# Group stage of an image-transformer layer with routed experts: query copies, the low input halves and the ranks on other engines or in other instructions

## The diff under test

Three things in the group stage. ScalarE writes the high halves of the keys ahead of those of the queries, and copies both halves of the last transposed queries; VectorE's `heads_t` goes. The subtraction for the low half of the shared expert's input moves from VectorE to GpSimd, at the head of its work of a group. The ranks compare three tiles in one instruction in place of one instruction for each tile.

```diff
--- before.py
+++ after.py
@@ -1308,7 +1308,7 @@
 
                 for u in range(GT):
                     act.wait_ge(s_qkn2, g * GT + (u + 1))
-                    for side, rows in enumerate((slice(0, 2), slice(0, 4, 2))):
+                    for side, rows in ((1, slice(0, 4, 2)), (0, slice(0, 2))):
                         heads = slice(side * H, side * H + H)
                         src = qkn2[:, u, heads, :][:, :, None, :].broadcast_to([T, H, 2, DH])
                         act.activation(stack2[:, u, heads, rows, :], src, ACT.Copy).then_inc(s_hi2, 1)
@@ -1336,8 +1336,10 @@
 
                 for u in range(GT):
                     act.wait_ge(s_st2_ps, g * (3 * GT) + (2 * GT + u + 1))
-                    act.activation(q_bd2[0:64, u, 2:6, 0, :], bank[2 * u][0:64, :].rearrange(
-                        "p (h s) -> p h s", h=4), ACT.Copy).then_inc(s_st2, 1)
+                    for e in range(2):
+                        own = slice(64 * e, 64 * e + 64)
+                        act.activation(q_bd2[own, u, 2:6, e, :], bank[2 * u][own, :].rearrange(
+                            "p (h s) -> p h s", h=4), ACT.Copy).then_inc((s_st2, s_q_bd2)[e], 1)
 
             def exponentials(g, n):
 
@@ -1580,7 +1582,7 @@
 
             def low_k(g):
                 for u in range(GT):
-                    pool.wait_ge(s_hi2, g * (2 * GT) + (2 * u + 2))
+                    pool.wait_ge(s_hi2, g * (2 * GT) + (2 * u + 1))
                     pool.tensor_tensor(stack2[:, u, H:2 * H, 1:4:2, :],
                                        qkn2[:, u, H:2 * H, :][:, :, None, :].broadcast_to([T, H, 2, DH]),
                                        stack2[:, u, H:2 * H, 0:4:2, :], ALU.subtract).then_inc(s_lo2_k, 1)
@@ -1596,6 +1598,13 @@
                         .then_inc(s_part_count, 1)
                 pool.wait_ge(s_part_count, g * GT + GT)
                 pool.sem_inc(s_counted, 1)
+
+            def input_low(g):
+                pool.wait_ge(s_x3_split, g * 2 + 1)
+                pool.tensor_tensor(x3_lo[:, :, :, :].rearrange("p h u s -> p (h u s)"),
+                                  x3_t[:, :, :, :].rearrange("p h u s -> p (h u s)"),
+                                  x3_hi[:, :, :, :].rearrange("p h u s -> p (h u s)"), ALU.subtract)\
+                    .then_inc(s_x3_split, 1)
 
             def dispatch(g):
 
@@ -1619,6 +1628,7 @@
             pool.wait_ge(s_pads_made, 2)
             low_k(1)
             for g in range(GROUPS):
+                input_low(g)
                 count(g)
                 if g + 2 < GROUPS:
                     low_k(g + 2)
@@ -1909,17 +1919,10 @@
 
             def low_q(g):
                 for u in range(GT):
-                    dve.wait_ge(s_hi2, g * (2 * GT) + (2 * u + 1))
+                    dve.wait_ge(s_hi2, g * (2 * GT) + (2 * u + 2))
                     dve.tensor_tensor(stack2[:, u, 0:H, 2:4, :],
                                       qkn2[:, u, 0:H, :][:, :, None, :].broadcast_to([T, H, 2, DH]),
                                       stack2[:, u, 0:H, 0:2, :], ALU.subtract).then_inc(s_lo2_q, 1)
-
-            def heads_t(g):
-
-                for u in range(GT):
-                    dve.wait_ge(s_st2_ps, g * (3 * GT) + (2 * GT + u + 1))
-                    dve.tensor_copy(q_bd2[64:128, u, 2:6, 1, :], bank[2 * u][64:128, :].rearrange(
-                        "p (h s) -> p h s", h=4)).then_inc(s_q_bd2, 1)
 
             def maxima(g):
 
@@ -1969,13 +1972,6 @@
                 layer_norms(payload[:, par, :, 1:1 + D], h2, None, s_x3n)
 
 
-            def input_low(g):
-                dve.wait_ge(s_x3_split, g * 2 + 1)
-                dve.tensor_tensor(x3_lo[:, :, :, :].rearrange("p h u s -> p (h u s)"),
-                                  x3_t[:, :, :, :].rearrange("p h u s -> p (h u s)"),
-                                  x3_hi[:, :, :, :].rearrange("p h u s -> p (h u s)"), ALU.subtract)\
-                    .then_inc(s_x3_split, 1)
-
             def spread(ap, n):
                 return ap[:, :, None].broadcast_to([T, GT, n])
 
@@ -1983,15 +1979,11 @@
 
                 cmp = g_cmp[:, :, 0:n * n].rearrange("p r (a c) -> p r a c", a=n)
                 eq = g_eq[:, :, 0:n * n].rearrange("p r (a c) -> p r a c", a=n)
-                for r in range(GT):
-                    other = values[:, r, :][:, None, :].broadcast_to([T, n, n])
-                    own = values[:, r, :][:, :, None].broadcast_to([T, n, n])
-                    dve.tensor_tensor(cmp[:, r, :, :], other, own, ALU.is_gt)
-                    last = dve.tensor_tensor(eq[:, r, :, :], other, own, ALU.is_equal)
-                link(last)
-                for r in range(GT):
-                    last = dve.tensor_tensor(eq[:, r, :, :], eq[:, r, :, :], tri, ALU.mult)
-                link(last)
+                other = values[:, :, None, :].broadcast_to([T, GT, n, n])
+                own = values[:, :, :, None].broadcast_to([T, GT, n, n])
+                dve.tensor_tensor(cmp, other, own, ALU.is_gt)
+                link(dve.tensor_tensor(eq, other, own, ALU.is_equal))
+                link(dve.tensor_tensor(eq, eq, tri[:, None, :, :].broadcast_to([T, GT, n, n]), ALU.mult))
                 link(dve.tensor_tensor(g_cmp[:, :, 0:n * n], g_cmp[:, :, 0:n * n], g_eq[:, :, 0:n * n], ALU.add))
                 link(dve.tensor_reduce(g_rank[:, :, 0:n], cmp, AX.X, ALU.add))
 
@@ -2092,10 +2084,8 @@
 
             def turn(i, par, loads, landed, first=False):
                 front = loads is not None
-                heads_t(i + 1)
                 maxima(i + 1)
                 if not first:
-                    input_low(i)
                     gate_logits(i)
                 if front:
                     rows(i + 2, par, loads)
@@ -2139,7 +2129,6 @@
             turn(GROUPS - 3, 0, GROUPS // 2 + 1, 96 * ((GROUPS - 3) // 2))
             turn(GROUPS - 2, 1, None, 96 * ((GROUPS - 1) // 2))
             last = GROUPS - 1
-            input_low(last)
             gate_logits(last)
             shared_product(last, range(GT))
             gate_probs(last)
```

## The computation

```python
# attention over the 64 images, 12 heads of 16
attn = einsum('nhld,nhmd->nhlm', _normalize(q), _normalize(k)) * exp(minimum(logit_scale, LOGIT_SCALE_MAX))
o = einsum('nhlm,nhmd->nhld', softmax(attn), v) * head_scale
h = h + o @ out_w.T + out_b
# router: softmax of eight scores, two of four groups kept, two of eight experts chosen
scores = softmax(x @ gate_w.T);  s = scores + gate_b
_, gidx = top_k(group_scores, 2);  s = where(keep, s, -inf);  _, idx = top_k(s, 2)
# shared expert
def shared_ffn(x, ...):
    h = (x @ Ws1 + Bs1) * (x @ Ws3 + Bs3)
    return swiglu(h) @ Ws2 + Bs2
```

## The kernel as it stood

| | |
|---|---|
| time, median of 3 runs | 3694.51 us (3689.23 to 3703.57) |
| the profiled execution's own time | 3694.71 us |
| its span | 3692.9 us |
| share of the span that each engine is busy | TensorE matmul 84%, VectorE 67%, ScalarE 53%, GpSimd 22% |
| the same between 2300 and 2573 us, inside the group stage | TensorE 226.60 of 273 us, VectorE 214.79, ScalarE 160.46, GpSimd 68.34 |
| granted TensorE clock there | 0.87 to 0.88 |
| from one group's lower-partition query copies to the next's, in the chain of waits | 2304.62, 2348.30, 2391.98 us |
| six high-half copies of one group on ScalarE (L1314), from 2337.19 us | 2.66 us |

### Profiler output for the unedited kernel

The page is one execution under the profiler, slowest core; times in us unless marked ns, Lnnn a source line. Parts: engine busy times, 40 slices in busy tenths (PEclk is TensorE's granted clock), DMA queues, the critical chain, the costliest instruction groups (busy, mean ns, idle before and its releaser), DMA issues.

```text
span 3692.9 us, 85387 instructions
## 1 busy us (share of the span) xinstructions
PE 3101.5 (84%) x28231; PEld 2632.6 (71%) x28232; DVE 2485.8 (67%) x8313; ACT 1962.9 (53%) x5023; POOL 829.9 (22%) x804
## 2 busy tenths in 40 slices
PE   6798998998988988986888888888888888598994
PEld 5677777777777777774667676776676776488884
DVE  4666666666666666664777777777777777566662
ACT  2455555555555555553555555555555555266663
POOL 1100000000000000001122222222222222277785
PEclk8999999999999999997988888888888888699997
DMA  2111011010110110100100111101000010266667
GB/s 68 44 33 33 25 33 30 27 33 26 32 33 25 33 33 25 33 20 11 37 27 27 32 27 33 28 27 27 27 27 27 27 27 27 60 104 102 100 103 151
DMA packets 138873, 151.47 MB, mean 41 GB/s; under 512 B 19633, under 2 KB 122049, under 8 KB 138472
## 3 DMA queue, kind: packets, MB, share of 16 engines
q1 hardware_dynamic: 96904, 107.12, 10.8%
q0 software_dynamic: 40608, 40.93, 7.1%
q10 hardware_dynamic: 1152, 0.80, 0.1%
HBM read 85.03 MB, written 73.47 MB: 43 GB/s over the span
## 4 chain that ended last, share of the span: by engine, by line
PE 52%; DVE 28%; issue 9%; ACT 7%; POOL 1%; DVEq 1%; SPq 1%; DMA 0%; POOLq 0%; ACTq 0%
PE bank L599 7%; PE bank L1107 6%; DVE row_max L1785 5%; PE bank L819 4%; PE bank L697 3%; PE bank L979 3%; PE bank L703 3%; PE bank L625 3%; ACT work_r L1199 2%; PE bank L879 2%; PE bank L1126 2%; DVE work_r L1913 2%; PE bank L884 2%; PE bank L686 2%; PE bank L822 2%
## 5 line engine op out<-in xcount | busy, mean ns | idle before, releaser
L1217 ACT ACTIVATE work<-bank 99x396 f32<-99x396 f32 x768 | 347.0, 502 | 540.5 <-PE bank L703 539.5
L1785 DVE TENSOR_REDUCE row_max<-bank 99x2 bf16<-99x396 f32 x768 | 401.2, 564 | 112.1 <-PE bank L686 107.1
L1547 POOL TENSOR_TENSOR work_r<-work,work_r 99x384 fp32r<-99x384 f32 x128 | 110.0, 876 | 1462.8 <-ACT work_r L1199 1462.8
L1642 POOL DMA_INDIRECT acc<-work x216 | 337.9, 1564 | 110.5 <-ACT work L1490 55.3
L697 PE MATMUL bank<-work_r 128*99 128x396 f32 x768 | 318.3, 414 | 39.6 <-DVE row_max L1785 29.7
L686 PE MATMUL bank<-work_r 128*99 128x198 f32 x1536 | 262.6, 280 | 88.1 <-DVE row_max L1785 82.2
L844 PE MATMUL bank<-ident_sb,work_r 128*128 128x128 f32 x1188 | 236.7, 375 | 117.0 <-POOL work_r L1584 117.0
L844 PEld LDWEIGHTS bank<-ident_sb,work_r 128*128 128x128 f32 x1188 | 205.3, 200 | 150.6 <-ACT work_r L1314 112.6
L703 PEld LDWEIGHTS bank<-neg_ident,row_max 99*99 99x99 bf16 x3072 | 266.3, 127 | 42.7
L1350 ACT ACTIVATE work<-bank 64x256 f32<-64x256 f32 x594 | 227.3, 383 | 109.2 <-PE bank L896 97.3
L599 PE MATMUL bank<-work 128*99 128x192 f32 x1536 | 282.4, 335 | 1.2 <-ACT work L1175 1.2
(11 more groups left out here) (239 smaller groups left out, 7626.0 us busy)
## 6 DMA issues: line engine op xcount, KB each, us to landing
work<-in_x SPq DMA_DIRECT2D x64, 588.0 KB
work<-slots SPq DMA_DIRECT2D x216, 97.0 KB
h_dram<-work SPq DMA_DIRECT2D x64, 148.5 KB
work<-h_dram SPq DMA_DIRECT2D x198, 48.0 KB, 2.2
acc<-work SPq DMA_DIRECT2D x198, 48.0 KB
out<-acc SPq DMA_DIRECT2D x4, 2376.0 KB, 20.4
acc<-work POOLq DMA_INDIRECT x216, 3.6
slots<-work,slot_i POOLq DMA_INDIRECT x198
```

The costliest lines, as they stand in the source:

```text
L1217: act.activation(probs[:, pair_slot(u, p), b, :], bank[4 + b][0:B, 0:2 * SEQ], ACT.Exp)\
L1642: pool.indirect_dma_start(acc[:, :], bass.IndirectOffsetOnAxis(ap=xs[:, r, b, ROW - 1:ROW].bitcast(U32), axis=0), y_x[:, r, b, :], None, c ...
L1785: dve.tensor_reduce(row_max[:, u, b, 2 * p:2 * p + 2], bank[2 + b][0:B, 0:2 * SEQ].rearrange("p (e s) -> p e s", e=2), AX.X, ALU.max).then ...
```

## Forecast, written ahead of the run

A ring over TensorE, ScalarE and VectorE of about 43.7 us bounds each turn. The gate 0.2 us earlier plus 0.1 to 0.2 us from VectorE, about 0.35 us in 33 turns, saves 11 us: 3683 us, range 3662 to 3702.

## Timing with the edit

Run time went up by 2.8%.

| | before | after |
|---|---|---|
| time, median | 3696.0 us (3689.23 to 3703.57, 4 runs) | 3797.06 us (3795.8 to 3799.88, 4 runs) |
| ratio after to before, 95% interval | | 1.0278 [1.026, 1.0295] |
| span of the profiled execution | 3692.9 us | 3794.4 us |

What follows compares the result with a forecast made beforehand.

Steps and rivals of the forecast that it cites:

- Keys first lets GpSimd start 0.44 us earlier, and with it the transposes: Group stage: with keys copied first, GpSimd's three subtractions, which pace the first transposes, start one ScalarE copy (0.44 us) earlier.
- Three more copies on ScalarE at 0.52 us each: Ahead of the expert rows' copies, ScalarE gains three query copies, 1.56 us a turn; its six end near 2349.8.
- The gate product 0.2 us earlier: After the expert rows' copies end at 2350.8, TensorE's gate product starts near 2350.9 in place of 2351.11.
- the ring of 43.7: Each of 33 group-stage turns is a ring over TensorE, ScalarE and VectorE of about 43.7 us.
- GpSimd has the input's low half ready in time: GpSimd's subtraction after its last scatter takes up to 2.6 us, done by 2354.3, before TensorE asks at 2355.4.
- VectorE's earlier end saves 0.1 to 0.2 us where the third shared product waits for it: In turns where the third shared product waits for VectorE, its earlier end saves some 0.1 to 0.2 us more.
- The ranks count as nothing: VectorE loses under 1 us in the ranks, counted as nothing because it waits for TensorE soon after.
- The way to slower, by ScalarE's 1.56 us ahead of the expert rows: Without earlier transposes, expert rows slip to 2351.3, GpSimd delays the shared product 0.8 us: 3720 us; slower by over 0.5%: 0.11.

## Looking back

### Why the prediction was wrong

Forecast were 3683 us and a small gain; the kernel took 3797 us, 2.8% longer. The main cause is a later start of TensorE's work in each turn, by 1.06 us, and a lower granted clock behind it, which costs another 1.95 us. The router's gate product starts 15.61 us after the unit queries in place of 14.55, and from there to the next unit queries the turn takes 31.77 us in place of 29.82: 3.01 us together, and 33 turns give 99 of the 101 us. When transposes that nobody reads were put into TensorE's three waits of a turn, both kernels took 27.5 us from the gate on and their clock was 0.92 to 0.93, against 0.87 before and 0.83 after; the changed kernel then took 3659 us and the old one 3637. So the 1.95 us are the clock. With the waits filled, 22.6 us of the 101 stay and not the 35 that 1.06 us make in 33 turns, since the added transposes put the old kernel's own gate product off by 0.39 us.

- **Keys first lets GpSimd start 0.44 us earlier, and with it the transposes.** The first half was right: GpSimd's three subtractions started 0.43 us and ended 0.46 us earlier. The step that failed is the second: VectorE's subtractions for the queries were left where they were in the sum. Behind GpSimd's start all three were held, 1.20 to 1.37 us each, where the first had taken 0.55; they ended 0.83 us later, and the residual, the slots and the expert rows behind them came 0.82 us later too. With the order alone changed, the old kernel took 3729 us in place of 3698. The Trainium skill, in "SBUF — State Buffer", section "SBUF: two separate sides", says that a VectorE instruction with two inputs in SBUF and a GpSimd instruction that reads SBUF contend for a shared pair of ports, which whichever starts first holds for its whole instruction, and that the other blocks. The trace agrees: each held subtraction of VectorE ended 0.41 to 0.42 us after one of GpSimd's.
- **Three more copies on ScalarE at 0.52 us each.** Too small: six copies took 3.67 us, 0.61 each, since copies that change the partition half each time don't overlap, where three of one half took 1.56. They began 0.2 us later in the turn than before (10.94 us in place of 10.72), not 0.44 us earlier, and ended at 14.61 us, against 13.2 in the forecast (by its own terms, 10.72 less 0.44 and six at 0.52, it should have said 13.4). With the six copies alone, the old kernel took 3744 us.
- **The gate product 0.2 us earlier.** It came 1.06 us later. The order alone put it off by 0.82 us, the copies alone by 0.84. With both, the sixth copy ended 0.23 us later than with the copies alone (14.61 and 14.38 us) and the gate product came 0.22 us later (15.61 and 15.39), so beside the copies the order counts by what it delays them.
- **TensorE's work behind the gate keeps its length.** This was not said, but the whole sum stood on it, and it is the larger miss. With the order alone the rest of the turn grew by 0.10 us, with the copies alone by 0.34; with both it grew by 1.95. The trace of the old kernel had the warning: its turns took 42.1 to 46.7 us, and the ring of 43.7 that the forecast used was two in a row near their mean. From the gate product on, a turn took 27.5 to 27.6 us where the granted clock was 1.00 and 32.2 us where it was 0.84, in both kernels, with 2.7 us of waits in either case; at 0.84 were 10 of 26 turns of the old kernel and 22 of 25 of the new. In the turn shown, twelve shared products took 3.60 us in place of 2.37 with no wait among them, at 1.2 GHz for most of them. Ahead of them TensorE had waited, 0.78 us of it for the sixth copy, and the granted clock over the whole stage fell from 0.87 to 0.83. The Trainium skill, in "TensorE: Matmul & The Clock Gate", section "HAM oscillation — how this bites in real kernels", tells of a loop whose waits for DMA data send TensorE back to the lower clock in every iteration. The trace agrees in kind, though the waits here are for other engines and each under 3 us: a turn with its waits runs at 0.82, and the same turn with the waits filled at 0.92.
- **GpSimd has the input's low half ready in time.** Right, with room to spare: it took 1.54 us (up to 2.6 forecast) and was done 2 us before TensorE asks. With that subtraction put back on VectorE, the new kernel took 3799 us, the same.
- **VectorE's earlier end saves 0.1 to 0.2 us where the third shared product waits for it.** Small at best: in the old kernel that wait was 0.08 to 0.10 us, in 12 of 26 turns.
- **The ranks count as nothing.** Right: with VectorE's query copies put back, the new kernel took 3731 us, the same as the old kernel with the order alone (3729), though the joined ranks and GpSimd's low half were still in.
- **The way to slower, by ScalarE's 1.56 us ahead of the expert rows.** Half of it happened: the transposes didn't come earlier, and the expert rows' copies ended 15.56 us after the unit queries (13.08 before); the other half, GpSimd holding up the shared product, did not, and the clock was not in its price of 3720 us.

Both delays together cost 101 us where 31 and 44 make 75. Ahead of the gate product they add less than their sum, so the excess is the clock's: with either alone, 7 or 9 of 26 turns ran from the gate product on at 0.84 and the others at 0.94 (29.1 us), with both 22 of 25 at 0.84. These counts are of one traced execution each. Open is why the clock stays low longer with both, and which of the three waits of a turn brings it down, since all were filled at once.

### What to carry to other kernels

When work moves to an engine that shares a resource, ask which of the two engines now starts first: a change of order by 0.44 us put three instructions behind another engine's. Where TensorE waits a little in every turn of a loop, its later work has no fixed length: a delay of 1 us cost 3, and transposes without use in the waits took 1.6% off the kernel before. One turn read from a trace need not stand for the others: compare several, and their granted clock, before adding up. Busy time that comes off an engine (80 us of VectorE here) is worth nothing by itself; what counts is what the engine that takes the work then holds up: 2.1 us more of copies on ScalarE put the gate product off by 0.84 us.

### What the runs showed of the hardware that was not expected

ScalarE's copies of 64x512 from PSUM start 0.49 us apart when they all lie in partitions 0 to 63, and 0.61 us apart when they alternate between partitions 0 to 63 and 64 to 127, though one takes 0.59 us in both cases; why is not shown. Seventeen extra transposes a turn, work that only fills waits, raised the granted clock from 0.83 to 0.92 and cut the time by 138 us, from 3797 to 3659. The part of a turn from the gate product on took 27.5 us at a granted clock of 1.00, 29.1 at 0.94 and 32.2 at 0.84, each to within 0.1 us in all but a few turns, whichever of the eight kernels it was in.
